# A transformer layer with sparsemax cross-attention: three stages one after the other, and the same work as one pipeline over 16 groups

**Trace summary.** How to read it: one execution, slowest core, us unless ns; L and a number is a source line. 1 busy time by engine, 2 the same in 40 slices (tenths; PEclk the granted TensorE clock), 3 DMA queues, 4 the chain that set the end, 5 groups by cost and what they waited for, 6 DMA issues and landing times. The chain is left out here.

```text
span 1010.3 us, 19833 instructions
## 1 busy us (share of the span) xinstructions
PE 880.7 (87%) x5257; PEld 628.5 (62%) x5257; DVE 766.1 (76%) x3162; ACT 599.9 (59%) x1951; POOL 172.8 (17%) x300
## 2 busy tenths in 40 slices
PE   3897979999998899998998556187999999999998
PEld 2565657676766677676775445166666766676754
DVE  5339999999989999899999920044788677767765
ACT  2353879899988899998999684032232223322220
POOL 1000000000001000010000000025344433443331
PEclk9999889999999899999999577568999989998999
DMA  5211101111111011110101000020000000000000
GB/s 213 98 54 48 48 2 54 51 46 18 49 55 47 7 53 53 51 47 11 53 6 45 6 6 7 7 85 1 6 7 6 10 5 5 6 10 5 5 6 16
DMA packets 46833, 33.06 MB, mean 33 GB/s; under 512 B 40396, under 2 KB 42710, under 8 KB 44566
## 3 DMA queue, kind: packets, MB, share of 16 engines
q1 hardware_dynamic: 45300, 30.93, 10.2%
q10 hardware_dynamic: 1442, 1.19, 0.4%
HBM read 25.41 MB, written 4.46 MB: 30 GB/s over the span
## 5 line engine op out<-in xcount | busy, mean ns | idle before, releaser
L790 DVE SCALAR_TENSOR_TENSOR junk_v<-s_sb,tau 128x257 bf16<-128x257 f32 x512 | 215.2, 492 | 1.1
L1328 PE MATMUL e_ps<-w_exp,xt 128*128 128x512 f32 x256 | 137.3, 664 | 0.0
L512 PE MATMUL k_ps<-ctx_sb,wk 128*128 128x257 f32 x512 | 129.5, 395 | 3.0 <-PEq L104 3.0
L664 ACT ACTIVATE junk_a<-s_sb,neg 128x257 bf16<-128x257 f32 x256 | 127.5, 521 | 3.2 <-DVE neg L836 3.2
L672 ACT ACTIVATE s_sb<-s_sb,neg 128x257 f32<-128x257 f32 x256 | 127.2, 514 | 0.1
L522 PE MATMUL v_ps<-wv,ctx_sb 128*128 128x256 f32 x512 | 127.1, 393 | 0.0
L757 DVE MAX8 top<-s_sb 128x8 f32<-128x257 f32 x256 | 98.6, 415 | 36.7 <-ACT s_sb L652 31.6
L535 PE MATMUL s_ps<-k_t,q_bd 64*128 64x258 f32 x512 | 91.9, 436 | 27.8 <-ACT s_sb L652 26.8
L512 PEld LDWEIGHTS k_ps<-ctx_sb,wk 128*128 128x128 f32 x512 | 92.6, 191 | 35.2 <-issue 24.5
L790 DVE SCALAR_TENSOR_TENSOR junk_v<-s_sb,low 128x257 bf16<-128x257 f32 x256 | 105.5, 485 | 0.6
L522 PEld LDWEIGHTS v_ps<-wv,ctx_sb 128*128 128x128 f32 x512 | 96.3, 198 | 15.3 <-issue 4.0
(11 more groups left out here) (188 smaller groups left out, 1470.3 us busy)
## 6 DMA issues: line engine op xcount, KB each, us to landing
ctx_sb<-in_ctx_t SPq DMA_DIRECT2D x16, 1028.0 KB, 4.8
x_sb<-in_x SPq DMA_DIRECT2D x4, 512.0 KB, 6.3
queries<-q_t SPq DMA_DIRECT2D x4, 512.0 KB, 2.6
q_bd<-queries SPq DMA_DIRECT2D x128, 16.0 KB, 1.8
al_wide<-al_t SPq DMA_DIRECT2D x128, 1.0 KB
o_t<-o_sb SPq DMA_DIRECT2D x128, 16.0 KB
w_exp<-in_w_exp SPq DMA_DIRECT2D x1, 2048.0 KB, 9.6
out_x<-acc SPq DMA_DIRECT2D x16, 128.0 KB, 1.7
```

Source lines behind the costliest of these rows:

```text
L512: mm = nc.tensor.matmul(k_ps[:, m, 0:LK], wk[:, c, m * P:(m + 1) * P], ctx_sb[:, g.c % 2, b, c, :], start=(c == 0), stop=(c == NC - 1))
L664: nc.scalar.activation(junk_a[:, r % JUNK, :], s_sb[:, g.c % 4, r // T, r % T, 0:LK], ACT.Relu, bias=neg4[:, g.c % 2, r:r + 1], accum_out= ...
L790: newton.post(v.scalar_tensor_tensor(junk_v[:, r % JUNK, :], row, t[:, 0, r:r + 1], row, ALU.is_gt, ALU.mult, accum_out=total[:, 0, r:r + 1]))
L1328: mm = nc.tensor.matmul(e_ps[:, p % 2, :], xt2[:, g.c % 2, c, :], w_exp[:, c, p * 512:(p + 1) * 512], start=(c == 0), stop=(c == NC - 1))
```

**Starting point.**

| | before |
|---|---|
| median of three runs | 1011.91 us |
| profiled execution | 1012.14 us |
| its span in the trace | 1010.3 us |
| TensorE matmul (PE) busy | 880.7 us, 87% |
| VectorE (DVE) busy | 766.1 us, 76% |
| ScalarE (ACT) busy | 599.9 us, 59% |
| GpSimd (POOL) busy | 172.8 us, 17% |
| mean granted TensorE clock | 0.914 |

**Computes.**

```python
x = x + xattn(layernorm(x), ctx)       # 16 heads of 16, weights by sparsemax
x = x + attn(layernorm(x))             # causal, softmax; 8 sequences of 256 rows
x = x + ffn(layernorm(x))              # 8 experts, the likeliest alone counts
...
def sparsemax(x):                      # clip(x - tau, 0), tau from the sorted row
    x = x - jnp.max(x, axis=-1, keepdims=True)
    zs = -jnp.sort(-x, axis=-1)
    ...
    return jnp.clip(x - tau, 0.0)
...
def ffn(x):
    probs = softmax(x @ router_w.T + router_b)
    y_all = einsum('bsd,eod->bseo', x, expert_w) + expert_b
    return y_all[top1] * max(probs)
```

**Patch.**

`fast_cross_attention`, `raise_flag` and the normal path of `attention_and_experts` become one function, `fused_layer`. In step k TensorE makes keys, values and scores of group k+1, VectorE searches group k, ScalarE refines and weighs group k-1, group k-2 is transposed and multiplied, k-3 is projected and normalised, k-4 and k-5 are in self-attention, and k-6 goes through its experts. There are 23 steps, written out without loops. Three PSUM banks serve keys, transposed weights and values in rotation, one bank serves every small result that ScalarE reads, one every result that VectorE reads. The block-diagonal queries and the gathered heads of the self-attention are moved by DMAs; GpSimd had masked and added them. ScalarE's exact sums and weights are cut into portions of two rows between other work. The bias of the projection is broadcast and added by VectorE. The old `attention_and_experts` stays as it was, but runs only if the flag says so, after `general_cross_attention`; `queries` returns its semaphores so that they can be cleared. The diff, cut to its core:

```diff
-        cross_attention(nc, a, x_sb, ident, quad_mask, miss, flag, ctx_sb, later, later_in)
-        attention_and_experts(nc, a, x_sb, ident, quad_mask, out, later, later_in)
+            done = queries(nc, a, x_sb, ident, quad_mask, wk, wv, wo, bk, q_bd, q_dram, vl_dram, u_sb, row, ctx_sb, ctx_in)
+            fused_layer(nc, a, x_sb, ident, miss, flag, wk, wv, wo, q_bd, q_dram, u_sb, ctx_sb, ctx_in, done, out)
+            general_cross_attention(nc, a, x_sb, ident, quad_mask, flag, wk, wv, wo, bk, q_dram, vl_dram, row)
+        attention_and_experts(nc, a, x_sb, ident, quad_mask, flag, out)
+STEPS = range(-1, NG + 6)
...
+ACT_USES = uses_of_bank((("turn_first", 4), ("last", 2), ("attend0", 5), ("gates", 6), ("qk", 4), ("values", 4), ("attend1", 5),
+                         ("probs", 4), ("turn_second", 5)))
+DVE_USES = uses_of_bank((("experts0", 6), ("bias", 6), ("experts1", 6), ("scores", 4), ("y", 3), ("proj", 5), ("experts2", 6),
+                         ("experts3", 6), ("route", 5)))
...
+            for name, g in (("key0", k + 1), ("key1", k + 1), ("turn0", k - 2), ("turn1", k - 2), ("value", k + 1)):
+                if there(g):
+                    uses[name, g, b] = divmod(len(uses), 3)
...
+        three_ps = ps("three_ps", [P, 3, 512])
         s_ps = ps("s_ps", [P, 2, 512])
         o_ps = ps("o_ps", [P, 512])
+        z_ps = ps("z_ps", [P, 2, 512])
+        act_ps, dve_ps = z_ps[:, 0, :], z_ps[:, 1, :]
...
+                def gather_attended(g):
+                    sp.wait_ge(act_bank_emptied, ACT_USES["attend1", g] + 1)
+                    for at in range(0, P, DH):
+                        j = at // DH % T
+                        sp.dma_start(o2_t[at:at + DH].rearrange("p c (b q) -> p (c b) q", b=G),
+                                     o2[at:at + DH, :, :, j * LQ:(j + 1) * LQ].rearrange("p c b q -> p (c b) q")).then_inc(o2_in, 16)
...
+                def experts(g, p):
+                    dve_room(f"experts{p}", g)
+                    for c in range(NC):
+                        mm = nc.tensor.matmul(dve_ps[:, :], xt2[:, g % 2, c, :], w_exp[:, c, p * 512:(p + 1) * 512],
+                                              start=(c == 0), stop=(c == NC - 1))
+                    mm.then_inc(dve_bank_made, 1)
...
             @block.tensor
             def _(pe):
...
+                def step(k):
+                    nxt, old, y, first, second, third = k + 1, k - 2, k - 3, k - 4, k - 5, k - 6
                     for b in range(G):
+                        if there(nxt):
+                            key(nxt, b, 0)
+                            key(nxt, b, 1)
+                        if b == 0 and there(first):
+                            turn_first(first)
+                        if b == 0 and there(old):
+                            turn_last(old)
+                        if b == 1 and there(second):
+                            attend(second, 1)
+                        if b == 2 and there(y):
+                            project(y)
+                        if b == 3 and there(first):
+                            turn_probs(first)
+                        if b and there(nxt):
                             scores(nxt, b - 1, 1)
+                        if b == 0 and there(k):
                             scores(k, G - 1, 1)
+                        if b == 0 and there(second):
+                            attend(second, 0)
+                        if b == 1 and there(third):
+                            experts(third, 1)
+                        if there(old):
+                            turn(old, b, 0)
+                        if b == 0 and there(third):
+                            turn_gates(third)
+                            experts(third, 0)
...
+                        if there(nxt):
+                            values(nxt, b)
...
             @block.vector
             def _(dve):
...
+                def step(k):
+                    nxt, y, first, second, third = k + 1, k - 3, k - 4, k - 5, k - 6
+                    largest(k, range(3 * T, ROWS))
+                    first_guess(k, lambda j: gates(third, j))
+                    sums_above(k, tau, range(ROWS))
+                    newton_round(k, tau, True, inv[:, 0, :], beside(
+                        j0=lambda: combine(third, 0), j2=lambda: combine(third, 1), j4=lambda: add_biases(third)))
+                    sums_above(k, tau, range(12))
+                    combine(third, 2)
+                    sums_above(k, tau, range(12, 14))
+                    combine(third, 3)
+                    sums_above(k, tau, range(14, ROWS))
...
+                    sums_above(k, low, range(8))
+                    mask_scores(first)
...
+                    add_output(y)
+                    sums_above(k, low, range(14, ROWS))
...
+                    threshold(k)
+                    add_attended(second)
...
+                    combine(third, 6)
+                    combine(third, 7)
+                    logits(second)
+                    likeliest(second)
...
```

More of the change, by code:

```diff
@@ L316, in cross_attention @@
[L316 to L327, removed]
+        ps = lambda name, shape: ctx.enter_context(nc.psum_tensor(name, shape, F32))
@@ L345, in fast_cross_attention @@
[L345 to L357, removed]
+        tau, low, total, ratio, inv, count, step_ = (small(n) for n in ("tau", "low", "total", "ratio", "inv", "count", "step_"))
@@ L369, in fast_cross_attention @@
[L369 to L386, removed]
@@ new lines, in _ @@
+                load_queries(0)
+                load_queries(1)
+                for k in STEPS:
+                    if there(k - 3):
+                        gather_output(k - 3)
+                    if there(k + 2) and k >= 0:
+                        load_queries(k + 2)
+                    if k == 0:
+                        for name, view in later.items():
+                            from_rows = a[name].to_broadcast(view.shape) if name in ("b_proj", "b_rt") else a[name]
+                            sp.dma_start(view[:], from_rows).then_inc(later_in, 16)
+                    if there(k - 4):
+                        spread_queries(k - 4)
+                    if there(k - 2):
+                        spread_last(k - 2)
+                    if there(k - 5):
+                        gather_attended(k - 5)
+                    if there(k + 3):
+                        load_ctx(k + 3)
+                    if there(k - 6):
+                        store(k - 6)
@@ L485, in check_sums, with root_of_first @@
                     pool.wait_ge(checked, at + 3)
-                def step(k, loads, search, refines, outputs, projects):
-                    last, old = k.plus(-1), k.plus(-2)
-                    for b in range(G):
-                        if b == 1 and projects:
-                            residual(k.plus(-3))
-                        if b == (2 if search else 1) and refines:
-                            refine(last)
-                        if b == 3 and outputs:
-                            check_sums(old)
+                def root_of_first(g):
+                    pool.wait_ge(var1_made, g + 1)
+                    nc.gpsimd.tensor_tensor(root1[:, :], var1[:, :], power[:, 0:1], ALU.pow).then_inc(root1_made, 1)
@@ L498, in _ @@
                 nc.gpsimd.memset(one[:, :], 1.0).then_inc(pool_first, 1)
                 pool.wait_ge(pool_first, 1)
-                steps(pool, step)
+                for k in STEPS:
+                    if there(k - 2):
+                        check_sums(k - 2)
+                    if there(k - 1):
+                        refine(k - 1)
+                    if there(k - 3):
+                        root_of_first(k - 3)
+                    if there(k - 5):
+                        root_of_second(k - 5)
@@ L502, in _, with three_room @@
             @block.tensor
             def _(pe):
-                def keys(g, b):
-                    n = g.n * G + b
-                    if b == 0:
-                        pe.wait_ge(ctx_in[g.c % 2], (g.half + 1) * 16)
-                    for m in range(NC):
-                        if not (g.c == 0 and b == 0):
-                            pe.wait_ge(k_kept, n * 2 + (m - 1))
-                        for c in range(NC):
-                            mm = nc.tensor.matmul(k_ps[:, m, 0:LK], wk[:, c, m * P:(m + 1) * P],
-                                                  ctx_sb[:, g.c % 2, b, c, :], start=(c == 0), stop=(c == NC - 1))
-                        mm.then_inc(k_made, 1)
+                def three_room(name, g, b):
+                    bank_use, bank = THREE_USES[name, g, b]
+                    if bank_use:
+                        pe.wait_ge(three_emptied[bank], bank_use)
+                    return three_ps[:, bank, :], three_made[bank]
@@ L526, in scores @@
                 def scores(g, b, pair):
-                    n = g.n * G + b
-                    pe.wait_ge(k_kept, n * 2 + 2)
+                    n = g * G + b
```

(161 more changed lines are left out.)

1628 lines of the change are left out of this document (963 added, 665 removed).

**Effect.** The kernel now needs 11.9% more time.

The changed kernel takes 1132.1 us (median of 4 runs, 1127.88 to 1133.04), the kernel before 1010.66 us beside it: a ratio of 1.1193, 95% interval 1.1158 to 1.1228. It is slower by 12%. The profiled execution has a span of 1130.5 us.

The account below looks back on a forecast made before the run. The prediction took TensorE's work, nearly full in both stages, to bound the full step: 72 us preparation + 131 first searches + 12 x 51 + 116 last steps = 931, about 935 us with fallback skips; 8 times in 10 between 885 and 990.

Parts of the forecast that it names:

- The work per step: Fused group: TensorE 31.4 + 20.5 = 51.9 us, VectorE 31.0 + 15.1 = 46.1 us, ScalarE about 37 us.
- I take 51 for handshakes: Each of twelve full steps: 51 us, from TensorE's sum of 50 us at a clock near 1.0, plus handshakes.
- if the clock stays near 1.0: TensorE's clock as in cross-attention: self part shrinks from 20.56 to 18.7 us, the group's sum to 50 us.
- The way to end slower: Half-microsecond waits at 18 PSUM-bank handovers a group: full step 60 us, kernel about 1043 us; slower: chance 0.14.
- The first searches: Start of the deeper pipeline: first four searches run nearly alone at 32.7 us each, 131 us in the sum.
- 51 + 116 + 4: Forecast's end: one full step, six steps without search, and skips of two fallbacks (931 to about 935 us).
- Some 116 us by estimate: Last six steps of the pipeline: they have no search and shrink, together some 116 us.
- the start: Preparation before the first threshold search: about 72 us, with the search seen to begin at 73 us before the change.
- the hand-over between the stages: Between cross-attention and self-attention with experts: remaining 87 us of the span, which the change removes.

**Why the prediction was wrong.**

It forecast 935 us, faster; the kernel took 1132 us, slower by 12%. The main cause is the length of a full step: 61.1 us, where 51 was forecast. The step is as long as a closed path through engines that each work their queue in order, and VectorE's first search pass lies on that path. With eight more row sums (3.3 us of VectorE) behind that pass, TensorE's wait for the expert sums grew from 4.1 to 7.4 us and the step by 3.6 us to 64.7; with the same eight behind the last pass, the wait stayed at 4.1 and the step grew by 1.0.

**The work per step was nearly right.** TensorE was put at 51.9 us a group, or 50 at a clock near 1.0, and is busy 52.2 at 0.94; ScalarE at 37 and is busy 38.1; VectorE at 46.1 and is busy 41.6.

**The step that failed: "I take 51 for handshakes".** It took the fullest engine's work, 50 us with the clock near 1.0, as the length of the step and added 1 us. That needs every handover to find its receiver ready. Here one bank serves nine results that VectorE must take in a fixed order, between search passes of 6.6 us. TensorE can't pass the expert biases until VectorE has ended the pass; VectorE can't begin the search until TensorE has made the last scores, late in its own step. The two stretches add: 12.0 us of ScalarE and VectorE, in which TensorE works only in part, and 49.3 us. One full step (length, busy PE, PEld, DVE, ACT, POOL with instructions, granted clock, DMA share, GB/s):

```profile
575.62:636.96 61.34, 52.06 (x321) 37.80 (x321) 41.71 (x194) 37.96 (x124) 3.17 (x8) 0.94 0.13 29
```

TensorE stands idle for 9.3 us where 1 was allowed: 5.8 us behind VectorE's guess and first pass, 2.8 us for ScalarE's copies of the transposed weights, 0.7 us for another of its copies. The condition "if the clock stays near 1.0" did not hold either: at 0.94 TensorE is busy 52.1 us in place of 50, of which about 3.4 us, by estimate, are the price of the lower clock. Over the nine steps from the seventh search to the sixteenth the error is 9 x 10.1 = 91 us.

**The way to end slower was named with nearly the right step, 60 us, and the wrong mechanism.** It charged half a microsecond to each of 18 handovers. When the first two expert sums were put ahead of the search, the step fell from 61.1 to 58.2 us with the number of handovers unchanged: the places of the handovers count. And TensorE's 9.3 us lie in six waits, one of them of 4.1 us, not in 18 alike; that 60 was near 61 is luck. Its total, 1043 us, was also too low, mainly by the two terms that follow.

**The first searches.** Four steps were put at 32.7 us, as in the kernel before. The third and the fourth took 41.2 and 43.1 us, with hardly anything but cross-attention. ScalarE's queue had row passes ahead of the two copies that TensorE waits for in every block. The four steps took 148 us in place of 131, 17 more; with the copies first they took 132, and the third alone 32.0.

**The end.** From the last search's first pass to the end, 51 + 116 + 4 = 171 us were forecast, and 250 passed: 79 us more. "Some 116 us by estimate" for the last six steps came from no row. Counted by the starts of TensorE's transposes of the gates, the step of the last search took 48 us and these six 202, and TensorE is busy 143 of them, at a granted clock of 0.84: its own work was over 116 us, without any wait. The other 59 us it stands. The chain in one of these steps shows what it waits for; start, length, engine, tile, line:

```profile
1051.38 1.57 PE z_ps L690 x16
1052.96 0.70 ACT f_o L897
1053.68 0.58 SPq L464
...
1057.52 0.60 SPq L464
1058.17 1.89 DMA f_ot<-f_o
1060.10 2.09 PE z_ps L698 x4
1062.29 0.44 DVE f_x L1199
1062.77 3.43 PE z_ps L728 x4
```

With no cross-attention left to fill the gaps, each link of a group's own chain shows: copy, a run of eight DMAs started one after another, their landing, projection, residual, experts in a bank that VectorE must empty. Both changes of order together shortened the steps before but left 255 us from the last first pass to the end. That a group's own chain sets the waiting part of the end is read from this one place; no kernel isolated it.

By these terms 935 + 91 + 17 + 1 + 79 + 8 makes 1131 us, the span (1130.5). The 1 comes from the fifth and sixth steps; the 8 are the start, where 72 us were counted before the first search pass: it began at 79.6 us, in the kernel before at 74.25.

**What the prediction had right:** the hand-over between the stages is gone, and the time after the last threshold fell from 423 to 217 us. That gain of 206 us is real; the steps before it gave back 321.

**What stays open:** whether any order of these queues brings the step near 50 us. With the copies first and the experts first together it stayed at 57.8. The chain there runs from the maxima over two passes to the mask of the self-scores, and in the step looked at TensorE stood for 4.6 us and lost about 4.9 us, by estimate, to a lower granted clock. With the later handovers moved forward as well it was 60.0, with a third path over the softmax: in one step TensorE waited 3.2 us for the residual sum and 2.1 us for the probabilities. These two paths are read from chains, not tested. So a step of 50 us wasn't shown to be possible with one bank for VectorE, and no run gave VectorE a second bank.

The Trainium skill, "Perfetto Trace Analysis", section "Optimization Strategy", says that regimes with different most-contended engines may gain by interleaving. Here the traces show such regimes (VectorE 95% busy, then TensorE 100%), and the interleaved kernel lost 12%. The same section of the Trainium skill takes repeating gaps on the engine that should be full as a possible sign of too little SBUF or PSUM for the next tile. The gap of 4.1 us before the expert biases, in every full step, is such a wait for a bank; but with the first expert sums ahead of the search it was gone, with no bank added, and a wait of up to 3.4 us for the same bank stood at a later place.

**What to carry to other kernels.**

When two pipelines are merged, the step is not the fullest engine's work plus a little: follow each shared buffer from the engine that waits for it to the place in the other engine's queue where it is emptied, and on to where that engine waits in turn, and add up the longest closed path. Work put into such a path costs its full time even on an engine that is a third idle. In a queue, put what another engine waits for ahead of what nobody waits for (here 9.2 us of a 41.2 us step), and price the last steps of a deeper pipeline from rows: the work that is left in each, and the length of one group's own chain (the second is argued here, not tested).

**What was not expected of the hardware.**

In every full step TensorE's granted clock fell twice, with TensorE busy 85% of it. Busy time by stretch of the changed kernel around these places: length, busy PE, PEld, DVE, ACT, POOL (instructions), granted clock, DMA share, GB/s.

```profile
575.60:583.67 8.07, 3.96 (x25) 2.79 (x24) 7.95 (x39) 2.60 (x10) 0.00 (x0) 1.00 0.15 22
583.67:588.60 4.93, 4.93 (x26) 2.96 (x26) 4.31 (x21) 2.74 (x9) 0.00 (x0) 0.65 0.13 19
588.60:604.60 16.00, 14.72 (x110) 11.24 (x108) 10.05 (x50) 10.86 (x35) 0.95 (x3) 1.00 0.07 10
604.60:609.00 4.40, 4.40 (x14) 3.56 (x14) 4.40 (x16) 0.95 (x4) 0.00 (x0) 0.61 0.00 0
```

After the wait before the expert biases the granted clock is 0.65 for 4.9 us, that is for most of them at 1.2 in place of 2.4 GHz, and 0.61 for 4.4 us behind the self-scores. A step loses about 0.35 x 4.93 + 0.39 x 4.40 = 3.4 us that way, by estimate from these two rows. Before the first fall TensorE had stood for 4.1 us; before the second it had been busy 14.7 of 16.0 us, lastly with the 32 small matmuls of the self-scores, and why the clock fell there stays open. The first fall seems to go with the wait: with the experts ahead of the search, which removes that wait, the granted clock was 0.97 in seven of the nine full steps; with eight more rows in front of it, where the wait is 7.4 us, it was 0.92 in all nine. So that wait is paid once as a gap and, as far as these runs show, once more as slow matmuls.

Each DMA of the head gathers held its issuing queue for about 0.6 us, so the eighth is issued 4.5 us after the first (1053.68 to 1058.17), and it lands 1.9 us later. In the nine full steps TensorE never waited for these DMAs; at the end it did so twice, 6.9 us in all.
